# The last network of a two-layer language-model tower: from a loop over pairs of chunks to one unrolled sequence over all eight, with the second layer's lag crossing the chunk borders

## The chip, the cores and the metric

One core of a Trainium2 chip runs the whole program. The metric is the device time of one execution in microseconds (us), a median over runs. The core has five engines with separate instruction streams: TensorE (PE in the profile; PEld is its loading of weights), VectorE (DVE), ScalarE (ACT), GpSimd (POOL) and SyncE (SP, which here only issues transfers). They wait for each other through semaphores.

## The reference

Four residual blocks run one after the other on 4096 tokens of width 128: a token embedding with a landmark attention, a bank of routed experts, a causal attention, and a soft tree of eight experts. Only the last one is touched by the change:

```python
    def _L1_ffn_ref(x, rw, rb, w1, b1, w2, b2):
        flat_x = x.reshape(b * s, dim)                          # 4096 tokens x 128
        leaf_probs = _leaf_probs(flat_x, rw, rb)                # 8 weights for each token
        h = jnp.einsum('nd,edh->neh', flat_x, w1) + b1[None]    # 8 experts x 512 hidden
        h = jax.nn.gelu(h, approximate=False)
        y = jnp.einsum('neh,ehd->ned', h, w2) + b2[None]
        out = jnp.einsum('ned,ne->nd', y, leaf_probs)
        return out.reshape(b, s, dim)
    ...
    h = h + _L1_ffn_ref(_layernorm(h, axis=-1), L1_ffn_rw, L1_ffn_rb, L1_ffn_w1, L1_ffn_b1, L1_ffn_w2, L1_ffn_b2)
```

All of it is float32.

## The kernel before

The tokens stand in columns: `xnT` (normalised) and `hT` (the residual) are 128 features by 4096 tokens. The last network takes them in `NC` = 8 chunks of `CH` = 512 tokens. A chunk has `HK` = 32 hidden blocks (8 experts by 4 blocks of 128 hidden features), and each block k goes through four engines' hands:

1. first product on TensorE (L1585): 128 hidden features by 512 tokens into one of four PSUM banks (`hidden_bank`, three in the tensor low, one in high), counted by `hid_mm`;
2. GELU with bias on ScalarE (L1145) into one of the `HB` = 4 slots of `hid` in `arena_b`, counted by `gelu_done`;
3. weighting on VectorE (L980): times the expert's probability for each token, which stands broadcast to all partitions in `pbc` (two halves in `arena_a`, 2 MB each, one for each chunk in turn), counted by `weighed`;
4. second product on TensorE (L1593), `LAG1` = 3 blocks behind the first, summed in PSUM bank 3 or 4 over the 32 blocks, counted by `used`. The biases of the second layer enter the same sum as a product with 8 rows (L1589).

In the trace one such product is two records of PE with two weight loads, each with a slot of its own.

When a chunk's 32 second products are done, VectorE adds the residual out of PSUM into `yT` (L983), TensorE turns `yT` in four transposes into bank 5 (L1599), ScalarE copies that to `yout` (L1149), and SP stores it to the output (L461), 256 KB. Then TensorE begins the next chunk.

What sets the order: nothing but the order in which each engine's code is written. All four engines run a loop `Fori(0, NC // 2)` whose body is two chunks (s = 0 and 1), so at every second border the engines jump back. Inside a chunk TensorE goes through k = 0 to 34: the first product of block k while k < 32, the second product of block k - 3 from k = 3 on. So the last three steps of a chunk hold second products only, and its first three hold first products only.

SP fills `pbc` from `leaf_rows`, a tensor in HBM into which the probabilities were stored. Since the loop's body is the same for all its rounds, it always loads two chunks ahead. For chunks 8 and 9, which don't exist, `leaf_rows` holds a copy of the first two chunks (L454), and the code behind the loop waits for these loads too:

```python
            for s in range(2):
                sp.wait_ge(yout_stored[s], 16 * (NC // 2 + 1))
                sp.wait_ge(pbc_loaded[s], 16 * (NC // 2 + 1))
```

Of the kernel before, what the change touches and what calls it, by code (L numbers as in the profile page):

```python
# [5 lines left out]
F32 = mybir.dt.float32  # L6
# [7 lines left out]
P = 128  # L14
# [65 lines left out]
HB = 4  # L80
HK = E * KF

# [24 lines left out]
def tower(nc, a):  # L107
    with ExitStack() as ctx:
# [156 lines left out]
        leaf_rows = nc.dram_tensor("leaf_rows", [E, N + 2 * CH], F32, kind="Internal")  # L265
# [72 lines left out]
        def hidden_bank(m):  # L338
            return bank[(0, 1, 2, 6)[m % 4]]

        def leaf_rows2(c):
            return leaf_rows.ap()[:, bass.ds(c * CH, CH)].partition_broadcast(P)
# [4 lines left out]
        def _(sp):  # L347
# [101 lines left out]
            def load_weights(c, s):  # L449
                sp.dma_start(pbc[:, s], leaf_rows.ap()[:, bass.ds(c * CH, CH)].partition_broadcast(P)).then_inc(pbc_loaded[s], 16)  # L450
            load_weights(0, 0)
            sp.wait_ge(leafT_copied, NC)
            sp.dma_start(leaf_rows.ap()[:, CH:N], leafT[:, CH:N]).then_inc(leaf_stored, 16)
            sp.dma_start(leaf_rows.ap()[:, N:N + 2 * CH], leafT[:, 0:2 * CH]).then_inc(leaf_stored, 16)  # L454
            sp.wait_ge(leaf_stored, 48)
            load_weights(1, 1)
            with sp.Fori(0, NC // 2) as i:
                for s in range(2):

                    sp.wait_ge(yout_ready, i * 2 + (s + 2))  # L460
                    sp.dma_start(a["out"].rearrange("(c t p) d -> c p t d", t=TC, p=P)[bass.ds(i * 2 + s, 1)].rearrange("c p t d -> (c p) t d"),  # L461
                                 yout[:, s]).then_inc(yout_stored[s], 16)

                    if s == 0:
                        sp.wait_ge(weighed, (i * 2 + 1) * HK)
                        sp.dma_start(pbc[:, 0], leaf_rows2(i * 2 + 2)).then_inc(pbc_loaded[0], 16)
                    else:
                        sp.wait_ge(weighed, (i * 2 + 2) * HK)
                        sp.dma_start(pbc[:, 1], leaf_rows2(i * 2 + 3)).then_inc(pbc_loaded[1], 16)
            for s in range(2):  # L470
                sp.wait_ge(yout_stored[s], 16 * (NC // 2 + 1))
                sp.wait_ge(pbc_loaded[s], 16 * (NC // 2 + 1))
# [77 lines left out]
        def _(dve):  # L550
# [422 lines left out]
            with dve.Fori(0, NC // 2) as i:  # L973
                for s in range(2):
                    dve.wait_ge(pbc_loaded[s], (i + 1) * 16)
                    for k in range(HK):
                        n = i * (2 * HK) + (s * HK + k)
                        dve.wait_ge(gelu_done, n + (1 + 4))
                        h = hid[:, (s * HK + k) % HB, :]
                        nc.vector.tensor_tensor(h, h, pbc[:, s, k // KF, :], ALU.mult).then_inc(weighed, 1)  # L980
                    dve.wait_ge(used, i * (2 * HK) + ((s + 1) * HK + HB))
                    dve.wait_ge(yT_mm, i * 2 + (s + 1))
                    nc.vector.tensor_tensor(yT, bank[3 + s], hT[:, bass.ds((i * 2 + s) * CH, CH)], ALU.add).then_inc(yT_ready, 1)  # L983
# [10 lines left out]
        def _(act):  # L994
# [139 lines left out]
            act.sem_inc(gelu_done, 4)  # L1134
            act.sem_inc(yout_ready, 1)
            for s in range(2):
                act.sem_inc(yout_stored[s], 16)
            with act.Fori(0, NC // 2) as i:
                for s in range(2):
                    for k in range(HK):  # L1140
                        m = s * HK + k
                        n = i * (2 * HK) + m
                        act.wait_ge(hid_mm, n + 1)
                        act.wait_ge(used, n + 1)
                        nc.scalar.activation(hid[:, m % HB, :], hidden_bank(m), ACT.Gelu,  # L1145
                                             bias=fb1[:, k // KF, k % KF:k % KF + 1]).then_inc(gelu_done, 1)
                    act.wait_ge(yT_mm, i * 2 + (s + 2))
                    act.wait_ge(yout_stored[s], (i + 1) * 16)
                    nc.scalar.copy(yout[:, s], bank[5].rearrange("p (t d) -> p t d", t=TC)).then_inc(yout_ready, 1)  # L1149
# [39 lines left out]
        def _(pe):  # L1189
# [385 lines left out]
            pe.sem_inc(used, HB)  # L1575
            pe.sem_inc(yT_mm, 1)
            with pe.Fori(0, NC // 2) as i:
                for s in range(2):
                    xc = xnT[:, bass.ds((i * 2 + s) * CH, CH)]
                    for k in range(HK + LAG1):  # L1580
                        m = s * HK + k
                        n = i * (2 * HK) + m
                        if k < HK:
                            pe.wait_ge(gelu_done, n + 1)
                            nc.tensor.matmul(hidden_bank(m), f1[:, k // KF, (k % KF) * P:(k % KF + 1) * P], xc,  # L1585
                                             start=True, stop=True).then_inc(hid_mm, 1)
                        if k == 0:

                            nc.tensor.matmul(bank[3 + s], fb2, leafT[:, bass.ds((i * 2 + s) * CH, CH)], start=True, stop=False)  # L1589
# [88 lines left out]
```

## Time and profile before

| | |
|---|---|
| runs | 1879.82, 1880.6, 1882.05 us; median 1880.6 |
| profiled execution | 1879.0 us, its span in the trace 1877.1 us, mean granted TensorE clock 0.954 |
| busy over the span | PE 92%, PEld 50%, DVE 53%, ACT 44%, POOL 9% |
| last network | from 1401.8 us to the span's end |

Times in the rows are in us from the span's start, unless marked ns. A row of the timeline gives the start, the time from the first record's start to the last one's end, the engine, the line, what is written and read, and how many records it merges; in brackets stands the idle time before it and what ended it. Matmul records overlap: their ends are modelled, and the pace is read from their starts. SPq, PEldq and the like are the sequencers of the engines.

### The profile page before, as it was taken

To read this page: it belongs to the slowest core of one execution; us is meant where nothing else is said; L and a number is where in the kernel's file an instruction comes from. 1 tells how busy PE (TensorE), PEld (TensorE's weight loads), DVE (VectorE), ACT (ScalarE), POOL (GpSimd) and SP (SyncE) were. 2 spreads that over 40 slices of the span, in tenths; PEclk is the share of its full clock that TensorE was granted. 3 is DMA by queue.
4 is the path that set the end of the run, shared out by engine and by line. 5 is a ranking of instruction groups with operands and counts; after the bars stand their busy time and mean duration, and the time that the engine had idled before them with its cause. 6 is when DMAs were issued, how large, how long until landed. Compare 5 with 4: busy or idle time off the path is not lost.

```text
span 1877.1 us, 28041 instructions
## 1 busy us (share of the span) xinstructions
PE 1719.7 (92%) x8860; PEld 937.7 (50%) x8861; DVE 988.0 (53%) x2047; ACT 833.7 (44%) x1727; POOL 162.3 (9%) x153
## 2 busy tenths in 40 slices
PE   6698879999969994889999999999899999999997
PEld 3693655555458883523444444443354444444443
DVE  7551456634324443688787877774144333333332
ACT  4125323324325552425666666666623343433432
POOL 0000000000471425440000000000000000000000
PEclk9799999999989997858999999999979999999998
DMA  6000000005022321230101010102011111101111
GB/s 213 1 1 1 1 6 1 1 1 213 28 87 68 85 75 49 87 128 25 35 18 35 18 35 18 35 2 91 1 52 43 51 50 50 36 14 50 50 50 50
DMA packets 69328, 87.23 MB, mean 46 GB/s; under 512 B 9557, under 2 KB 51802, under 8 KB 68074
## 3 DMA queue, kind: packets, MB, share of 16 engines
q1 hardware_dynamic: 65138, 77.61, 12.9%
q0 software_dynamic: 4096, 8.40, 1.5%
q8 instruction: 55, 0.90, 0.2%
q14 instruction: 39, 0.32, 0.1%
HBM read 62.55 MB, written 23.23 MB: 46 GB/s over the span
## 4 chain that ended last, share of the span: by engine, by line
PE 83%; DVE 6%; POOL 3%; ACT 3%; issue 3%; DMA 1%; SPq 0%; DVEq 0%; ACTq 0%; POOLq 0%
PE high L1508 10%; PE low L1585 9%; PE low L1473 6%; PE low L1593 6%; PE high L1593 6%; PE low L1406 4%; PE high L1415 4%; PE high L1490 4%; PE high L1585 3%; PE low L1231 2%; DVE arena_c L938 2%; PE high L1321 2%; PE low L1490 2%; PE high L1516 2%; PE high L502 2%
## 5 line engine op out<-in xcount | busy, mean ns | idle before, releaser
L938 DVE TENSOR_REDUCE arena_c<-low 128x1 f32<-128x512 f32 (+3 forms) x640 | 351.0, 601 | 93.3 <-PE low L1473 70.0
L980 DVE TENSOR_TENSOR arena_b<-arena_b,arena_a 128x512 f32<-128x512 f32 x256 | 177.0, 692 | 263.3 <-ACT arena_b L1145 258.5
L1128 ACT ACTIVATE arena_c<-high 128x512 f32<-128x512 f32 (+3 forms) x426 | 212.7, 539 | 79.7 <-PE high L1490 42.1
L1473 PE MATMUL low<-arena_a 96*128 96x512 bf16 (+3 forms) x640 | 235.8, 377 | 9.0 <-DMA arena_a<-qk_parts 6.7
L1145 ACT ACTIVATE arena_b<-low,arena_b 128x512 f32<-128x512 f32 x192 | 132.0, 687 | 184.5 <-PE low L1585 184.5
L1585 PE MATMUL low<-xnT,arena_a 128*128 x384 | 196.0, 595 | 1.4 <-DVE arena_c L972 1.4
L1508 PE MATMUL high<-arena_c,arena_b 128*32 128x512 f32 (+3 forms) x1280 | 189.7, 540 | 1.2
L1128 ACT ACTIVATE arena_c<-low 128x512 f32<-128x512 f32 x214 | 115.5, 540 | 88.3 <-PE low L1493 65.2
L1490 PE MATMUL high<-arena_a 99*128 99x512 bf16 (+3 forms) x426 | 146.6, 350 | 4.5 <-ACT arena_c L1128 4.5
L1090 ACT ACTIVATE arena_b<-low,arena_b 128x128 f32<-128x128 f32 x320 | 91.5, 368 | 111.5 <-PE low L1406 111.5
L1473 PEld LDWEIGHTS low<-arena_a 96*128 96x128 bf16 x640 | 63.4, 99 | 154.8 <-DVE arena_c L938 104.4
L1593 PE MATMUL low<-arena_b,arena_a 128*128 128x512 f32 x256 | 128.9, 592 | 0.0
L1593 PE MATMUL high<-arena_b,arena_a 128*128 128x512 f32 x256 | 128.8, 592 | 0.0
L1585 PEld LDWEIGHTS low<-xnT,arena_a 128*128 128x128 f32 x384 | 71.7, 190 | 92.4 <-issue 88.6
L1163 POOL DMA_INDIRECT xbuf<-arena_b x64 | 62.5, 976 | 436.7 <-DVE arena_b L810 417.5
L1415 PE MATMUL high<-arena_a,arena_b 128*128 x640 | 93.0, 289 | 0.2 <-ACT arena_b L1090 0.2
L1406 PE MATMUL low<-arena_b 128*128 128x128 f32 x640 | 91.0, 286 | 0.7
L1406 PEld LDWEIGHTS low<-arena_b 128*128 128x128 f32 x640 | 79.1, 194 | 8.1 <-issue 3.3
L1415 PEld LDWEIGHTS high<-arena_a,arena_b 128*128 128x128 f32 x640 | 78.6, 191 | 4.6 <-issue 0.4
L1593 PEld LDWEIGHTS low<-arena_b,arena_a 128*128 128x128 f32 x256 | 48.6, 190 | 61.5 <-issue 60.5
L1593 PEld LDWEIGHTS high<-arena_b,arena_a 128*128 128x128 f32 x256 | 48.6, 190 | 61.2 <-issue 61.2
L1490 PE MATMUL low<-arena_a 99*128 99x512 bf16 x214 | 75.1, 351 | 2.8 <-ACT arena_c L1128 2.8
(271 smaller groups left out, 2409.2 us busy)
## 6 DMA issues: line engine op xcount, KB each, us to landing
arena_a<-leaf_rows SPq DMA_DIRECT2D x10, 2048.0 KB, 9.2
arena_a<-in_w SPq DMA_DIRECT2D x4, 2048.0 KB, 18.5
qk_parts<-arena_b SPq DMA_DIRECT2D x16, 384.0 KB, 3.8
arena_a<-qk_parts SPq DMA_DIRECT2D x32, 192.0 KB
xbuf<-arena_b SPq DMA_DIRECT2D x2, 2560.0 KB, 21.6
arena_b<-xbuf SPq DMA_DIRECT2D x80, 64.0 KB, 1.8
ybuf<-arena_b SPq DMA_DIRECT2D x80, 64.0 KB
arena_a<-qk_parts SPq DMA_DIRECT2D x32, 128.0 KB
```

The costliest lines, as they stand in the source:

```text
L938: nc.vector.tensor_reduce(pm[:, v % 2, qt, s:s + 1], bank[n % SB][:, 0:w], X, ALU.max).then_inc(s1_read, 1)
L980: nc.vector.tensor_tensor(h, h, pbc[:, s, k // KF, :], ALU.mult).then_inc(weighed, 1)
L1090: nc.scalar.activation(hb[:, s % 2, q, :], bank[2 + s % 2][:, q * P:(q + 1) * P], ACT.Gelu, bias=b1s[:, s, q:q + 1]).then_inc(hb_ready, 1)
L1128: nc.scalar.activation(PT[n % WR][:, q0:CH], bank[SB + n % SB][:, q0:CH], ACT.Exp).then_inc(exp_done, 1)
L1145: nc.scalar.activation(hid[:, m % HB, :], hidden_bank(m), ACT.Gelu, bias=fb1[:, k // KF, k % KF:k % KF + 1]).then_inc(gelu_done, 1)
L1406: last = nc.tensor.matmul(bank[2 + s % 2][:, q * P:(q + 1) * P], w1s[:, s % 2, q * P:(q + 1) * P], xbT[:, s % 2, :], start=True, stop=True)
L1415: last = nc.tensor.matmul(bank[4 + s % 2][:, 0:P], hb[:, s % 2, q, :], w2[:, bass.ds(e, 1), q, :].rearrange("p e d -> p (e d)"), start=(q ...
L1473: last = nc.tensor.matmul(out[:, 0:w], QS[0:KS_ROWS, u % RING, qt * P:(qt + 1) * P], KS[0:KS_ROWS, u % RING, CH * s:CH * s + w], start=Tru ...
L1490: last = nc.tensor.matmul(out[:, q0:CH], KS[0:KROWS, u % RING, j * P:(j + 1) * P], QS[0:KROWS, u % RING, i * CH + q0:(i + 1) * CH], start= ...
L1508: nc.tensor.matmul(bank[6 + m % 2][32 * g:32 * g + 32, q0:CH], V1[:, (u // H1) * TB + j, u % H1, :], PT[n % WR][:, q0:CH], start=(j < 4 if ...
L1585: nc.tensor.matmul(hidden_bank(m), f1[:, k // KF, (k % KF) * P:(k % KF + 1) * P], xc, start=True, stop=True).then_inc(hid_mm, 1)
L1593: last = nc.tensor.matmul(bank[3 + s], f2[:, q // KF, q % KF, :], hid[:, (m - LAG1) % HB, :], start=False, stop=(q == HK - 1))
```

## The change

The loops of all four engines become straight code over n = 0 to 255 (`NH` = 8 times 32). TensorE's second product of block n - 3 is issued at step n whether or not that block belongs to the chunk of n. The residual's sum stands at step k = 3 of the next chunk on VectorE (`ADD1` - 1), the transposes at step k = 5 on TensorE and the copy at step k = 5 on ScalarE (`TURN1`); the bias product stands right before a chunk's first second product, at k = 3, where it stood behind the first product of k = 0. `hid` has six slots instead of four. SP loads each `pbc` once, eight loads in place of ten; the padding of `leaf_rows`, its store and the waits for the two last loads are gone. The semaphores' head starts (`sem_inc`) give way to conditions in the code.

```diff
 LAG1 = 3
-HB = 4
+HB = 6
 HK = E * KF
+NH = NC * HK
+ADD1 = LAG1 + 1
+TURN1 = LAG1 + 2
...
# SP
-            load_weights(0, 0)
+            def load_weights(c):
+                if c >= 2:
+                    sp.wait_ge(weighed, (c - 1) * HK)
+                sp.dma_start(pbc[:, c % 2], leaf_rows.ap()[:, c * CH:(c + 1) * CH].partition_broadcast(P)).then_inc(pbc_loaded[c % 2], 16)
+            load_weights(0)
             sp.wait_ge(leafT_copied, NC)
             sp.dma_start(leaf_rows.ap()[:, CH:N], leafT[:, CH:N]).then_inc(leaf_stored, 16)
-            sp.dma_start(leaf_rows.ap()[:, N:N + 2 * CH], leafT[:, 0:2 * CH]).then_inc(leaf_stored, 16)
-            sp.wait_ge(leaf_stored, 48)
-            load_weights(1, 1)
-            with sp.Fori(0, NC // 2) as i:
-                for s in range(2):
...
-                    sp.wait_ge(yout_ready, i * 2 + (s + 2))
...
-                    if s == 0:
-                        sp.wait_ge(weighed, (i * 2 + 1) * HK)
-                        sp.dma_start(pbc[:, 0], leaf_rows2(i * 2 + 2)).then_inc(pbc_loaded[0], 16)
-                    else:
-                        sp.wait_ge(weighed, (i * 2 + 2) * HK)
-                        sp.dma_start(pbc[:, 1], leaf_rows2(i * 2 + 3)).then_inc(pbc_loaded[1], 16)
+            sp.wait_ge(leaf_stored, 32)
+            load_weights(1)
+            for c in range(NC):
+                if c + 2 < NC:
+                    load_weights(c + 2)
+                sp.wait_ge(yout_ready, c + 1)
+                sp.dma_start(a["out"].rearrange("(c t p) d -> c p t d", t=TC, p=P)[c], yout[:, c % 2]).then_inc(yout_stored[c % 2], 16)
             for s in range(2):
-                sp.wait_ge(yout_stored[s], 16 * (NC // 2 + 1))
-                sp.wait_ge(pbc_loaded[s], 16 * (NC // 2 + 1))
+                sp.wait_ge(yout_stored[s], 16 * (NC // 2))
...
# VectorE (its loop of before is left out here)
+            for n in range(NH + ADD1):
+                c, k = divmod(n, HK)
+                if n < NH:
+                    if k == 0:
+                        dve.wait_ge(pbc_loaded[c % 2], 16 * (c // 2 + 1))
+                    dve.wait_ge(gelu_done, n + 1)
+                    h = hid[:, n % HB, :]
+                    nc.vector.tensor_tensor(h, h, pbc[:, c % 2, k // KF, :], ALU.mult).then_inc(weighed, 1)
+                if c > 0 and k == ADD1 - 1:
+                    y = c - 1
+                    dve.wait_ge(used, HK * c)
+                    if y > 0:
+                        dve.wait_ge(yT_mm, y)
+                    nc.vector.tensor_tensor(yT, bank[3 + y % 2], hT[:, y * CH:(y + 1) * CH], ALU.add).then_inc(yT_ready, 1)
...
# ScalarE (likewise)
+            for n in range(NH + TURN1 + 1):
+                c, k = divmod(n, HK)
+                if n < NH:
+                    act.wait_ge(hid_mm, n + 1)
+                    if n >= HB:
+                        act.wait_ge(used, n - HB + 1)
+                    nc.scalar.activation(hid[:, n % HB, :], hidden_bank(n), ACT.Gelu,
+                                         bias=fb1[:, k // KF, k % KF:k % KF + 1]).then_inc(gelu_done, 1)
+                if c > 0 and k == TURN1:
+                    y = c - 1
+                    act.wait_ge(yT_mm, y + 1)
+                    if y >= 2:
+                        act.wait_ge(yout_stored[y % 2], 16 * (y // 2))
+                    nc.scalar.copy(yout[:, y % 2], bank[5].rearrange("p (t d) -> p t d", t=TC)).then_inc(yout_ready, 1)
...
# TensorE (likewise)
+            for n in range(NH + TURN1 + 1):
+                c, k = divmod(n, HK)
+                if n < NH:
+                    if n >= 4:
+                        pe.wait_ge(gelu_done, n - 3)
+                    nc.tensor.matmul(hidden_bank(n), f1[:, k // KF, (k % KF) * P:(k % KF + 1) * P], xnT[:, c * CH:(c + 1) * CH],
+                                     start=True, stop=True).then_inc(hid_mm, 1)
+                if LAG1 <= n < NH + LAG1:
+                    y, q = divmod(n - LAG1, HK)
+                    if q == 0:
+                        if y >= 2:
+                            pe.wait_ge(yT_ready, y - 1)
+                        nc.tensor.matmul(bank[3 + y % 2], fb2, leafT[:, y * CH:(y + 1) * CH], start=True, stop=False)
+                    pe.wait_ge(weighed, n - LAG1 + 1)
+                    nc.tensor.matmul(bank[3 + y % 2], f2[:, q // KF, q % KF, :], hid[:, (n - LAG1) % HB, :],
+                                     start=False, stop=(q == HK - 1)).then_inc(used, 1)
+                if c > 0 and k == TURN1:
+                    y = c - 1
+                    pe.wait_ge(yT_ready, y + 1)
+                    if y > 0:
+                        pe.wait_ge(yout_ready, y)
```

TensorE at the first border, before. L1593 are second products, L1599 the transposes, L1585 first products, L1589 the bias product; an ISA or REGISTER_ALU row is the sequencer's work for the loop's counters.

```order
L1593 MATMUL low<-arena_b,arena_a 128x512 [waits weighed] x4
L1596 REGISTER_ALU
L1599 MATMUL high<-ident,arena_b 128x128 [waits yout_ready,yT_ready]
L1599 MATMUL high<-ident,arena_b 128x128 x3
L1584 REGISTER_ALU
L1585 ISA [waits gelu_done]
L1585 MATMUL low<-xnT,arena_a 128x512
L1589 REGISTER_ALU
L1589 MATMUL high<-arena_c,arena_b 128x512
L1584 REGISTER_ALU
L1585 MATMUL low<-xnT,arena_a 128x512 [waits gelu_done]
```

The same border after the change, where L1573 are first products, L1582 second ones, L1580 the bias product and L1590 the transposes:

```order
L1582 MATMUL low<-arena_b,arena_a 128x512 [waits weighed]
L1573 MATMUL high<-xnT,arena_a 128x512 [waits gelu_done]
L1580 MATMUL high<-arena_c,arena_b 128x512
L1582 MATMUL high<-arena_b,arena_a 128x512 [waits weighed]
L1573 MATMUL low<-xnT,arena_a 128x512 [waits gelu_done]
L1582 MATMUL high<-arena_b,arena_a 128x512 [waits weighed]
L1573 MATMUL low<-xnT,arena_a 128x512 [waits gelu_done]
L1582 MATMUL high<-arena_b,arena_a 128x512 [waits weighed]
L1590 MATMUL high<-ident,arena_b 128x128 [waits yT_ready]
L1590 MATMUL high<-ident,arena_b 128x128 x3
L1573 MATMUL low<-xnT,arena_a 128x512 [waits gelu_done]
```

First and second products now go on in turn across the border, the bias product has moved down to the new chunk's first second product, and the transposes stand between two pairs of products, two steps below it.

SP at the end of its code, before. L461 is the output's store, L469 the load of `pbc` for a chunk two ahead, and the last row holds the waits behind the loop.

```order
L460 REGISTER_ALU
L461 ISA [waits yout_ready]
L461 DMA out_h<-arena_b 128x4x128
L468 REGISTER_ALU
L469 ISA [waits weighed]
L469 DMA arena_a<-leaf_rows 128x8x512
L457 REGISTER_ALU
L457 COMPARE_AND_BRANCH
L108 UNCONDITIONAL_BRANCH [waits yout_stored1,pbc_loaded1,pbc_loaded0,yout_stored0]
```

SP's end after, where L452 loads `pbc` and L462 stores the output:

```order
L452 DMA arena_a<-leaf_rows 128x8x512 [waits weighed]
L462 DMA out_h<-arena_b 128x4x128 [waits yout_ready]
L452 DMA arena_a<-leaf_rows 128x8x512 [waits weighed]
L462 DMA out_h<-arena_b 128x4x128 [waits yout_ready] x3
L111 UNCONDITIONAL_BRANCH [waits yout_stored1,yout_stored0]
```

No load stands behind the last stores, and the last row waits for stores alone.

ScalarE at the start of the network, before (L1132 is the tree's sigmoid, L1145 the GELU):

```order
L1132 ACT_TABLE_LOAD
L1132 ACTIVATE arena_b<-arena_b 128x224 [waits node_ready]
L1138 UNCONDITIONAL_BRANCH [waits loaded3]
L1138 ISA
L1145 ACT_TABLE_LOAD [waits used]
L1145 ACTIVATE arena_b<-low,arena_b 128x512 [waits hid_mm]
L1143 REGISTER_ALU
L1145 ACTIVATE arena_b<-low,arena_b 128x512 [waits used,hid_mm]
```

The same place after:

```order
L1127 ACT_TABLE_LOAD
L1127 ACTIVATE arena_b<-arena_b 128x224 [waits node_ready]
L1135 ACT_TABLE_LOAD [waits hid_mm]
L1135 ACTIVATE arena_b<-low,arena_b 128x512 [waits loaded3]
L1135 ACTIVATE arena_b<-low,arena_b 128x512 [waits hid_mm] x2
```

The load of the GELU's table waited for TensorE's early increment of `used` and now waits for the first product (`hid_mm`).

## Rows read from the trace of the kernel before

**Rows 1.** The page: the engines' shares of the chain that ended last.
```profile
PE 83%; DVE 6%; POOL 3%; ACT 3%; issue 3%; DMA 1%; SPq 0%; DVEq 0%; ACTq 0%; POOLq 0%
```

**Rows 2.** Busy time by stage: length, busy of PE, PEld, DVE, ACT, POOL; clock; DMA.
```profile
1406.70:1864.90 458.20, 450.27 (x1060) 196.70 (x1059) 181.81 (x263) 181.86 (x263) 0.00 (x0) 1.00 0.14 41
```

**Rows 3.** TensorE around the third chunk border: start, us, what, records.
```profile
1563.89 1.02 PE L1593 MATMUL low<-arena_b,arena_a 128*128 128x512 f32 x2
...
1570.76 3.60 PE L1593 MATMUL low<-arena_b,arena_a 128*128 128x512 f32 x8
1575.35 0.66 PE L1599 MATMUL high<-ident,arena_b 128*128 128x128 f32 x4 [1.00 <-DVE arena_b L983]
1575.84 1.02 PE L1585 MATMUL low<-xnT,arena_a 128*128 x2
1576.80 1.12 PE L1589 MATMUL high<-arena_c,arena_b 8*128 x2
1577.85 1.98 PE L1585 MATMUL low<-xnT,arena_a 128*128 x4
...
1580.53 1.02 PE L1593 MATMUL high<-arena_b,arena_a 128*128 128x512 f32 x2
```

**Rows 4.** TensorE at the border before it, where the loop jumps back.
```profile
1517.31 0.66 PE L1599 MATMUL high<-ident,arena_b 128*128 128x128 f32 x4 [0.99 <-DVE arena_b L983]
1517.91 1.12 PE L1585 MATMUL low<-xnT,arena_a 128*128 x2
1518.96 1.12 PE L1589 MATMUL low<-arena_c,arena_b 8*128 x2
```

**Rows 5.** The loop's own instructions on TensorE: min/median/max ns.
```profile
L1577 PEldq COMPARE_BRANCH  x4: 76/208/215, 1517.4 to 1865.0; - x4
```

**Rows 6.** ScalarE and VectorE around the border of rows 3.
```profile
1570.96 0.69 ACT L1145 ACTIVATE arena_b<-high,arena_b 128x512 f32<-128x512 f32 x1 [1.03 <-PE high L1585]
...
1571.68 0.69 DVE L980 TENSOR_TENSOR arena_b<-arena_b,arena_a 128x512 f32<-128x512 f32 x1 [1.03 <-ACT arena_b L1145]
...
1574.61 0.69 DVE L983 TENSOR_TENSOR arena_b<-low,hT 128x512 f32<-128x512 f32 x1 [2.24 <-PE low L1593]
...
1576.12 0.59 ACT L1149 COPY arena_b<-high 128x512 f32<-128x512 f32 x1 [4.48 <-PE high L1599]
```

**Rows 7.** TensorE in unrolled code of the first attention: products, transposes, products.
```profile
210.42 3.60 PE L1261 MATMUL low<-xnT,arena_b 128*128 128x512 f32 x8
213.85 0.60 PE L1270 MATMUL high<-ident,arena_c 128*128 128x128 f32 x4
214.29 1.06 PE L1280 MATMUL high<-arena_a,arena_c 128*128 128x128 f32 x8
```

**Rows 8.** The queue on SP, its last two DMAs.
```profile
1866.32 0.38 SPq L461 DMA_DIRECT2D out_h<-arena_b  x1
1866.95 0.39 SPq L469 DMA_DIRECT2D arena_a<-leaf_rows  x1
```

**Rows 9.** What SP waited for from 1860 us on: total, times, longest.
```profile
SPq L472 <- DMA arena_a<-leaf_rows: 7.8, 1, 7.8
SPq L471 <- DMA out_h<-arena_b: 1.4, 1, 1.4
```

**Rows 10.** The eight output stores, from issue to landing.
```profile
DMA to landing us min/median/max: 2.4/2.5/2.7
```

**Rows 11.** The network's start: table load, first GELU, first weighting, first second-layer product.
```profile
1401.34 1.28 ACT L1145 ACT_TABLE_LOAD   x1 [9.33 <-PEq L1575]
...
1402.98 0.69 ACT L1145 ACTIVATE arena_b<-low,arena_b 128x512 f32<-128x512 f32 x1 [0.36 <-PE low L1585]
...
1405.98 2.50 DVE L980 TENSOR_TENSOR arena_b<-arena_b,arena_a 128x512 f32<-128x512 f32 x4 [4.82 <-DMA arena_a<-leaf_rows]
...
1406.73 1.12 PE L1593 MATMUL low<-arena_b,arena_a 128*128 128x512 f32 x2
```

**Rows 12.** Fetches of program code from 700 to 1300 us: packets, MB, share.
```profile
q8 instruction: 27, 0.44, 0.3%
```

More of the change, by code:

```diff
@@ L264, in tower @@
         leaf3 = arena_b[:, 5632:5632 + NT * 8].rearrange("p (t i) -> p t i", i=8)
-        leaf_rows = nc.dram_tensor("leaf_rows", [E, N + 2 * CH], F32, kind="Internal")
+        leaf_rows = nc.dram_tensor("leaf_rows", [E, N], F32, kind="Internal")
         loaded, tok_loaded, loaded0, zeroed = sem("loaded"), [sem(f"tok_loaded{b}") for b in range(B)], sem("loaded0"), sem("zeroed")
@@ L339, in hidden_bank @@
             return bank[(0, 1, 2, 6)[m % 4]]
-        def leaf_rows2(c):
-            return leaf_rows.ap()[:, bass.ds(c * CH, CH)].partition_broadcast(P)
         blk = ctx.enter_context(nc.Block())
@@ L972, in _ @@
                 nc.vector.tensor_copy(leafT[:, c * CH:(c + 1) * CH], bank[1 + c % 2][0:E, :]).then_inc(leafT_copied, 1)
[L973 to L983, printed above, removed]
+            for n in range(NH + ADD1):
[12 more added lines that the diff above has]
+                    nc.vector.tensor_tensor(yT, bank[3 + y % 2], hT[:, y * CH:(y + 1) * CH], ALU.add).then_inc(yT_ready, 1)
         def ot_copy(act, u, i):
@@ L1133, in _ @@
             act.wait_ge(loaded3, 16 * (4 + 4))
[L1134 to L1149, printed above, removed]
+            for n in range(NH + TURN1 + 1):
[12 more added lines that the diff above has]
+                    nc.scalar.copy(yout[:, y % 2], bank[5].rearrange("p (t d) -> p t d", t=TC)).then_inc(yout_ready, 1)
         @blk.gpsimd
@@ L1574, in _ @@
             pe.wait_ge(loaded5, 16 * 2)
[L1575 to L1589, printed above, removed]
-                        if k >= LAG1:
-                            q = k - LAG1
-                            pe.wait_ge(weighed, n + (1 - LAG1))
-                            last = nc.tensor.matmul(bank[3 + s], f2[:, q // KF, q % KF, :], hid[:, (m - LAG1) % HB, :],
-                                                    start=False, stop=(q == HK - 1))
-                            last.then_inc(used, 1)
-                    pe.wait_ge(yT_ready, i * 2 + s + 1)
-                    pe.wait_ge(yout_ready, i * 2 + (s + 1))
```

4 lines of the change are left out of this document (removed).

## Prediction

> **What bounds the kernel now.** I read the page's chain first: 83% of the span is TensorE's, and only 3% is "issue", time in which no wait is shown [rows 1]. The last network begins at 1401.8 us. By stage, TensorE is busy for 450.27 of the 458.20 us from 1406.7 to 1864.9 at a granted clock of 1.00, the 2.4 GHz level, while VectorE and ScalarE are busy for 182 us each [rows 2]. So in this network only TensorE's stream of products counts, with whatever stands between two products. The timeline of TensorE gives its pace: eight products lie between the starts 1563.89 and 1570.76, 0.859 us each [rows 3].
>
> Next I looked for places off that pace. There are two kinds: the chunk borders, and the end, where no engine works any more and the span goes on for over 10 us [rows 8, 9].
>
> **A border.** The merged row of the last four second products starts at 1570.76; at 0.859 us each their slots end at 1574.20. The transposes start at 1575.35, after the residual's sum [rows 3, 6]: 1.15 us without a product. The profile writes 1.00 there, because it draws a matmul's end later than its slot's. The four transposes take 0.49 us of slot (1575.35 to 1575.84). From there to the first second product at 1580.53 are 4.69 us for five products, four first ones and the bias product; five at the pace would be 4.30, so 0.39 are lost around the bias product, whose neighbours start 0.96 and 1.05 us apart [rows 3].
>
> **A border with a jump back** costs more: transposes to bias product take 1.65 us (1517.31 to 1518.96) against 1.45 in rows 3, so 0.20 [rows 3, 4]. TensorE's compare-and-branch takes 208 ns in the median [rows 5], the same size. Three borders have one.
>
> **The change, part by part.**
> *Borders.* At seven borders TensorE has first products to issue while VectorE makes the sum. The question is whether all partners come in time. A first product starting at 1569.90 is followed by its GELU at 1570.96 and its weighting at 1571.68, done at 1572.37 [rows 6]: about 2.5 us after its start. (1569.90 is one slot of 0.859 before 1570.76 in rows 3.) Its second product comes three blocks later, some 3 x 1.72 + 0.86 = 6.0 us after it, so 3.5 us are spare. The last second product of a chunk now ends before the first product of k = 3 starts; the sum stands behind k = 3's weighting, so it starts about 2.5 us after that first product and ends at 3.2. The transposes stand behind k = 5's second product. Between k = 3's first product and them are seven products, one of them the bias product: about 6.4 us. So 3.2 us are spare, and the wait of the transposes ends nothing. Queued behind the sum on VectorE is k = 4's weighting, whose GELU ends only some 1.7 us after k = 3's did, so it waits for ScalarE as now. On ScalarE the copy of 0.59 us [rows 6] stands behind k = 5's GELU and ahead of k = 6's. The transposes' result starts it 0.77 us after they start (1575.35 to 1576.12), so it is over after 1.36; k = 6's first product starts 0.49 after the transposes and is ready to be read 1.06 later, at 1.55. It just fits, and even a late GELU there has 3.5 us of cover.
> Saved: 7 x 1.15 = 8.05 us. The transposes themselves remain, at 0.49; in the unrolled first attention four of them between products take 0.44 (213.85 to 214.29), and start right at the end of eight records at the pace [rows 7], so a dense stream does not make them dearer. The 0.39 around the bias product remain, since it still stands between 128-row products. Bounds: if the transposes' weights lost twice what a change to and from the bias product loses at one side, 0.2, a border would keep 0.4 of its 1.15, and 5.25 would be saved. If the 0.39 came from the loop's register work, eight of them, 3.1 us, would go too.
> *Jumps.* 3 x 0.20 = 0.6 us.
> The Trainium skill's page "Advanced Engine Details and Errata" (section Control Flow Timing) has a compare-and-branch at about 108 ns. By that, three would give 0.3 instead of 0.6; the median row and the difference of the two borders both say 0.2 each, and they decide.
> *The end.* SP issues the last store at 1866.32 and the load of the chunk that doesn't exist at 1866.95 [rows 8]. Behind the loop it waits 1.4 us for the store and then 7.8 us for that load [rows 9]. A store takes 2.4 to 2.7 us to land [rows 10], so about 1868.9; the load ends about 1876.7, and the span 0.4 later. Both loads for chunks that don't exist go, and nothing else is left behind the store: 7.8 us saved. Bounds: 7.4, if the rest of the program's end takes a little longer without cover, and 8.0, with SP's counter and branch work gone too.
> *The start.* The weights for chunk 0 land at 1405.98, the weighting begins then, and the first second product at 1406.73 [rows 11]. This load is issued at the same place as before. TensorE has its four first products and the bias product ahead of it in both kernels, so starting a little earlier, without head starts and loop set-up, gains nothing. The GELU table's load of 1.28 us waited for nothing on the path before and ended before the first GELU at 1402.98; now it comes behind the first product. That GELU then ends about 1.28 later, 1402.98 + 1.28 + 0.69 = 1404.95, which is 1.0 us before the weights land. So zero; if the cover were gone it would cost 1.28. The three table loads at the jumps back go too; they hid behind the first products.
> *The rest.* Two more slots of `hid`, one store of 32 KB fewer and static addresses: no engine of this stage waits for them, zero.
>
> **Sum.** 8.05 + 0.6 + 7.8 = 16.45 us. The span goes from 1877.1 to about 1860.6, the profiled execution's own time from 1879.0 to 1862.6. The median of the runs stands 1.6 above that execution, so I forecast 1880.6 - 16.45 = 1864.1 us, 0.9% less.
>
> **The rivals.**
> *The borders give nothing.* The sum or the copy comes late at its new place, or the transposes in the stream open a gap as large as the old one. For it: the copy fits by only 0.2 us. Against it: the 3.2 us and 3.5 us above. Then only 0.6 + 7.8 are saved: 1872.2. 6%.
> *The end gives nothing.* That is the case if something other than the load fills the last 8 us. Against it: SP's wait of 7.8 names the load. Then 8.65 are saved: 1871.9. 5%.
> *The loss around the bias product goes as well*, since the register work ahead of it is gone. For it: each first product of before has such work ahead. Against it: the other first products have it too and keep the pace, so it looks like the change from 128 rows to 8. Then 19.5 are saved: 1861.1. 10%.
> *Slower: program fetches.* The straight code of eight chunks must be fetched where a loop of two was. The unrolled attention fetched 27 packets of 16 KB each (0.44 MB) in 600 us on one of two code queues [rows 12], or 21 in 465 us. If each stopped TensorE for as long as a small transfer takes to land, 2.5 us [rows 10], that is 52 us, less the 16.45: 1916. It decides from 0.8 us a fetch on. Against it: all "issue" time of the chain is 3% of the span, though most of it is unrolled [rows 1]. 3%.
> The Trainium skill's page "Runtime: NRT & Kernel Launch" (section Instruction fetch mechanics) holds that crossing a 16 KiB block is mostly hidden and that it is a taken branch out of the loaded blocks that stalls. By that, this rival falls and the jumps gain at least what I count; the 0.20 at a jump agrees in sign, and no row shows a crossing by itself.
> *The change does nothing*, gains and losses cancelling: 1880. 2%.
>
> **How the numbers follow.** The forecast has the remaining 74%. Its own range takes the bounds: at least 5.25 + 0.6 + 7.4 = 13.25 saved, at most 8.05 + 0.35 for cheaper transposes + 0.6 + 8.0 = 17.0, and about 1 us either way for medians that lie between 1879.8 and 1882.1: 1862.5 to 1868.2. The third rival extends it down to 1860.5. The two at 1872 stay outside, with the slow ones: 16 in 100. A difference under 0.2%, 3.8 us, is about what a measurement of this kernel can't tell from no change. All gaining cases are beyond it, so faster has 95%, no change 2%, slower 3%.
>
> **What the profile after would show.** Transposes with no idle time ahead, and the start of one to the next 55 + 0.86 + 0.39 + 0.49 = 56.7 us apart instead of 57.8 and 58.0; the sum on VectorE waiting for neither; four transposes in 0.44 to 0.49; the first second product still at about 1406.7 behind the landing of `pbc`; one GELU table load; the last store landing 2.5 us after its issue and the span ending 0.4 later. The forecast is wrong if TensorE shows a gap at the transposes or at the first product behind them, if the pace is above 0.859, or if SP's last wait is not the store's.

## The result

The median fell from 1880.19 us (6 runs, 1876.39 to 1882.05) to 1870.09 us (6 runs, 1865.42 to 1871.9); the ratio is 0.9939, with a 95% interval of 0.9925 to 0.9953. The direction was right. The forecast, 1864.1 with a range of 1860.5 to 1868.2, promised 16 us; 10 came.

The profiled execution took 1865.42 us, the fastest of its six. The page's header, its line of busy times and its chain look much as before the change, with 2% of DMA in the chain where 1% stood [rows 1]:

```profile
span 1863.1 us, 27132 instructions
...
PE 1717.6 (92%) x8860; PEld 937.2 (50%) x8861; DVE 987.6 (53%) x2047; ACT 829.5 (45%) x1724; POOL 163.0 (9%) x153
...
PE 83%; DVE 6%; POOL 3%; ACT 3%; issue 3%; DMA 2%; SPq 0%; DVEq 0%; ACTq 0%; POOLq 0%
```

Two executions differ ahead of the changed code too: the first store into `leaf_rows` is issued at 1391.41 us here and at 1395.39 before, a difference of 4 us in code that is the same. In the twelve other runs below the same store stands anywhere between 1393.13 and 1398.68, so this is chance. So I measure from that store to the span's end: 481.71 us before, 471.69 after, 10.02 less. That agrees with the gain of the medians, 10.1, and it can be taken apart.

**The border.** TensorE's timeline at the third border, which answers to [rows 3]:

```profile
1575.85 1.02 PE L1573 MATMUL low<-xnT,arena_a 128*128 128x512 f32 x2
...
1577.57 1.02 PE L1573 MATMUL high<-xnT,arena_a 128*128 128x512 f32 x2
1578.52 1.12 PE L1580 MATMUL high<-arena_c,arena_b 8*128 8x512 f32 x2
1579.57 1.13 PE L1582 MATMUL high<-arena_b,arena_a 128*128 128x512 f32 x2
1580.54 1.02 PE L1573 MATMUL low<-xnT,arena_a 128*128 128x512 f32 x2
...
1583.11 1.02 PE L1582 MATMUL high<-arena_b,arena_a 128*128 128x512 f32 x2
1583.97 0.60 PE L1590 MATMUL high<-ident,arena_b 128*128 128x128 f32 x4
1584.40 1.02 PE L1573 MATMUL low<-xnT,arena_a 128*128 128x512 f32 x2
```

No idle time stands ahead of the transposes; they take 0.43 us (1583.97 to 1584.40). From one group of transposes to the next it is 56.62 us at every border, 57.8 and 58.0 before. The 0.40 us around the bias product are still there: the four starts from 1577.57 on stand 0.95, 1.05 and 0.97 apart. The weight loads at that place:

```profile
1578.52 0.29 PEld L1580 LDWEIGHTS high<-arena_c,arena_b 8*128 8x128 f32 x2 [0.76 <-issue]
1579.57 0.30 PEld L1582 LDWEIGHTS high<-arena_b,arena_a 128*128 128x128 f32 x2 [0.76 <-issue]
1580.11 0.19 PEld L1573 LDWEIGHTS low<-xnT,arena_a 128*128 128x128 f32 x1 [0.24 <-issue]
```

The weights of the first product at 1580.54 are loaded from 1580.11 on, 0.43 us ahead of it. Those of the bias product, and of the second product behind it, are loaded only when these products themselves start (1578.52, 1579.57).

ScalarE at the first border, where the copy had to fit between two GELUs (compare [rows 6]):

```profile
1470.07 0.69 ACT L1135 ACTIVATE arena_b<-low,arena_b 128x512 f32<-128x512 f32 x1 [1.03 <-PE low L1573]
1471.36 0.59 ACT L1142 COPY arena_b<-high 128x512 f32<-128x512 f32 x1 [0.61 <-PE high L1590]
1472.22 0.69 ACT L1135 ACTIVATE arena_b<-low,arena_b 128x512 f32<-128x512 f32 x1 [0.28 <-PE low L1573]
```

The copy (L1142) starts 0.63 us after the transposes, whose start is 1470.73, and is done 0.28 us before the next GELU can begin, which then waits for TensorE as always.

**The end.** TensorE and SP at the last store, and SP's last wait for data; this answers to [rows 8, 9]:

```profile
1859.05 0.66 PE L1590 MATMUL high<-ident,arena_b 128*128 128x128 f32 x4 [0.78 <-DVE arena_b L978]
...
1860.35 0.37 SPq L462 DMA_DIRECT2D out_h<-arena_b  x1
```

```profile
SPq L464 <- DMA out_h<-arena_b: 1.9, 1, 1.9
```

From the last transposes to the end are now 4.05 us, where 12.22 stood (1864.88 to 1877.1).

**The start** is where the forecast broke. SP's first two issues, then all engines up to the first second products, then the landing times of the eight loads of `pbc`; this answers to [rows 11]:

```profile
1391.41 0.29 SPq L446 DMA_DIRECT2D leaf_rows<-arena_c  x1
1392.87 0.39 SPq L452 DMA_DIRECT2D arena_a<-leaf_rows  x1
```

```profile
1397.24 2.84 PE L1573 MATMUL low<-xnT,arena_a 128*128 128x512 f32 x6 [0.77 <-DVE arena_c L964]
...
1398.44 1.28 ACT L1135 ACT_TABLE_LOAD   x1 [10.42 <-PE low L1573]
...
1400.87 1.12 PE L1580 MATMUL low<-arena_c,arena_b 8*128 8x512 f32 x2
...
1407.34 2.50 DVE L972 TENSOR_TENSOR arena_b<-arena_b,arena_a 128x512 f32<-128x512 f32 x4 [10.16 <-DMA arena_a<-leaf_rows]
...
1408.08 2.08 PE L1582 MATMUL low<-arena_b,arena_a 128*128 128x512 f32 x2 [6.09 <-DVE arena_b L972]
...
1409.95 1.91 PE L1573 MATMUL low<-xnT,arena_a 128*128 128x512 f32 x2
...
1411.66 0.90 PE L1582 MATMUL low<-arena_b,arena_a 128*128 128x512 f32 x1
```

```profile
DMA to landing us min/median/max: 14.3/14.5/16.1
```

The load of 2 MB takes 14.3 to 16.1 us to land, where the ten loads of its kind took 9.0 to 10.7 before the change. The first one starts VectorE's work 14.47 us after its issue, where it was 9.10 (1396.88 to 1405.98). Its form has not changed: the DMA queue moved 1048 packets of over 2 KB around it, and 1064 before, when the dropped store of 32 KB stood there too. TensorE has its four first products and the bias product behind it at 1401.99 and stands for 6.09 us. The stretches around that (columns as in [rows 2]) show what follows:

```profile
1401.90:1408.10 6.20, 0.11 (x2) 0.02 (x1) 0.76 (x2) 0.26 (x1) 0.00 (x0) 0.79 0.80 156
1408.10:1412.00 3.90, 3.90 (x5) 1.83 (x6) 1.74 (x3) 0.10 (x1) 0.00 (x0) 0.50 0.57 158
1412.00:1416.00 4.00, 4.00 (x10) 1.69 (x9) 1.39 (x2) 1.67 (x3) 0.00 (x0) 0.97 0.81 167
```

Behind the wait the granted clock is 0.50, the 1.2 GHz level, for 3.9 us, and a product takes 1.7 to 1.9 us instead of 0.86.

The account, profile against profile, all in us:

| piece | forecast | measured |
|---|---|---|
| first store of `leaf_rows` to first second product | 0 | 11.34 to 16.67: +5.33 |
| lower clock behind the wait | 0 | +2.08 |
| borders and jumps, from the first second product to the last transposes, at full clock | -8.65 | 458.15 to 448.89: -9.26 |
| last transposes to the end | -7.8 | 12.22 to 4.05: -8.17 |
| sum | -16.45 | -10.02 |

448.89 is that stretch in the runs below in which TensorE doesn't wait for `pbc` and no lower clock follows (pitch17k, pitch18k, split16k, split20k; 448.90 in pitch18k_timed). In the changed kernel it is 450.97, and the difference is the clock's 2.08.

### The profile page after: what moved, and what is told of

It is laid out like the page before. It is cut to its first block, busy times and chain, and to the rows that moved or that the text cites. A ratio compares the mean times of both kernels' runs of the same rounds, so it can differ in the third digit from the quotient of the medians.

```text
span 1863.1 us, 27132 instructions
## 1 busy us (share of the span) xinstructions
PE 1717.6 (92%) x8860; PEld 937.2 (50%) x8861; DVE 987.6 (53%) x2047; ACT 829.5 (45%) x1724; POOL 163.0 (9%) x153
## 3 DMA queue, kind: packets, MB, share of 16 engines
q1 hardware_dynamic: 63042, 73.38, 13.7%
## 4 chain that ended last, share of the span: by engine, by line
PE 83%; DVE 6%; POOL 3%; ACT 3%; issue 3%; DMA 2%; SPq 0%; DVEq 0%; ACTq 0%; POOLq 0%
PE high L1501 10%; PE low L1573 9%; PE low L1466 6%; PE low L1582 6%; PE high L1582 6%; PE low L1399 4%; PE high L1408 4%; PE high L1483 4%; PE high L1573 3%; PE low L1224 2%; DVE arena_c L930 2%; PE high L1314 2%; PE low L1483 2%; PE high L1509 2%; PE high L494 2%
## 5 line engine op out<-in xcount | busy, mean ns | idle before, releaser
L1573 PE MATMUL low<-xnT,arena_a 128*128 128x512 f32 x384 | 196.8, 595 | 0.8 <-DVE arena_c L964 0.8
L1582 PE MATMUL low<-arena_b,arena_a 128*128 128x512 f32 x256 | 132.4, 599 | 6.1 <-DVE arena_b L972 6.1
L1582 PE MATMUL high<-arena_b,arena_a 128*128 128x512 f32 x256 | 130.6, 594 | 0.0
L1573 PEld LDWEIGHTS low<-xnT,arena_a 128*128 128x128 f32 x384 | 72.6, 191 | 89.8 <-issue 88.7
L1582 PEld LDWEIGHTS low<-arena_b,arena_a 128*128 128x128 f32 x256 | 48.8, 192 | 69.1 <-issue 61.4
L1582 PEld LDWEIGHTS high<-arena_b,arena_a 128*128 128x128 f32 x256 | 48.3, 190 | 62.3 <-issue 61.4
## 6 DMA issues: line engine op xcount, KB each, us to landing
arena_a<-leaf_rows SPq DMA_DIRECT2D x8, 2048.0 KB, 14.5
```

Source lines behind the costliest of these rows:

```text
L1573: nc.tensor.matmul(hidden_bank(n), f1[:, k // KF, (k % KF) * P:(k % KF + 1) * P], xnT[:, c * CH:(c + 1) * CH], start=True, stop=True).then ...
L1582: nc.tensor.matmul(bank[3 + y % 2], f2[:, q // KF, q % KF, :], hid[:, (n - LAG1) % HB, :], start=False, stop=(q == HK - 1)).then_inc(used, 1)
```

## The experiments

Medians of the kernel before differ a little from chip to chip, so ratios are compared. Theory A: the diff's one-line edit of `leaf_rows` from `[E, N + 2 * CH]` to `[E, N]` puts the rows of that HBM tensor 16384 bytes apart instead of 20480, and so makes every load of `pbc` slow; the first one is not hidden. This line is not in the excerpt of the diff ahead of the prediction, whose text only names the padding. The theory's rivals stand in the expectations.

**pitch20k**

```diff
-        leaf_rows = nc.dram_tensor("leaf_rows", [E, N], F32, kind="Internal")
+        leaf_rows = nc.dram_tensor("leaf_rows", [E, N + 2 * CH], F32, kind="Internal")
```

> The changed kernel, with one edit: the rows of leaf_rows in HBM stand 20480 bytes apart again instead of 16384 (the two added chunks of each row are never written nor read). Theory A (the distance of the rows sets the load's speed): the eight 2 MB loads of pbc land in 9.1 to 9.7 us as before the change instead of 14.3 to 16.1, TensorE's wait of 6.1 us ahead of the first second product shrinks to under 1 us and the slow clock behind it goes, so the span from the first store into leaf_rows to the end falls from 471.7 us to about 465.3, and the median is 16 us below the kernel before, near 1864. Theory B (the load is slower because the copy of two chunks is not stored any more, or because the straight code issues it in another form): loads stay at 14.4 us, median stays near 1870. Theory C (a whim of those executions): either landing time may appear, and the two kernels' medians agree.

Measured: 1863.46 us (4 runs) beside 1879.41, ratio 0.9908 (0.9891 to 0.9924). Loads land in 8.7 to 9.7 us. The profile from the first store to the end has 466.16 us. Its start:

```profile
1396.51 0.40 SPq L452 DMA_DIRECT2D arena_a<-leaf_rows  x1
...
1403.85 1.12 PE L1580 MATMUL low<-arena_c,arena_b 8*128 8x512 f32 x2
...
1405.90 2.50 DVE L972 TENSOR_TENSOR arena_b<-arena_b,arena_a 128x512 f32<-128x512 f32 x4 [5.74 <-DMA arena_a<-leaf_rows]
1406.64 0.50 PEld L1582 LDWEIGHTS low<-arena_b,arena_a 128*128 128x128 f32 x2 [2.50 <-DVE arena_b L972]
...
1408.51 1.75 PE L1573 MATMUL low<-xnT,arena_a 128*128 128x512 f32 x2
```

Theory A holds, B and C fall: one declaration accounts for 5.53 us of the profile (471.69 to 466.16). But the expectation had the wait under 1 us, no lower clock and 465.3. TensorE still waits 1.68 us here, and products at the lower clock follow: the stretch from the first second product to the last transposes takes 450.54 us, 1.65 above the 448.89. So the start isn't free even at 20480.

**flat16k**

```diff
-        leaf_rows = nc.dram_tensor("leaf_rows", [E, N], F32, kind="Internal")
+        leaf_flat = nc.dram_tensor("leaf_rows", [E * (N + 2 * CH)], F32, kind="Internal")
+        leaf_view = leaf_flat.ap()[0:E * N].rearrange("(e n) -> e n", n=N)
...
```

In the stores and the loads `leaf_view` takes the place of `leaf_rows.ap()`.

> The changed kernel with leaf_rows as large as before the change (163840 bytes), but its rows still 16384 bytes apart. If the distance of the rows is what counts (theory A), loads land in 14.4 us and the time is that of the changed kernel, near 1870. If it is the tensor's size, and with it the place of whatever is allocated behind it, loads land in 9.2 us and the time is near 1864.

Measured: 1869.58 us beside 1879.41, ratio 0.9943 (0.9926 to 0.9959), loads 14.4 to 15.7 us, TensorE's wait 6.2 us. The distance of the rows counts, not the tensor's size.

**before_pitch32k** (the kernel before, `[E, 2 * N]`)

> The kernel before with one edit: rows of leaf_rows 32768 bytes apart instead of 20480. Theory A, if it holds for powers of two or multiples of 16384 in general: loads land in 14 us or more, the first second product waits some 5 us longer, with slow clock behind it 1 us more, and the last load ends the span 5 us later: 11 us slower than before, near 1891. Theory B: unchanged, 1880.

Measured: 1890.49 us beside 1879.41, ratio 1.0052 (1.0032 to 1.0072). Loads of 14.2 to 15.9 us appear in the looped kernel too. The first second product waits 4.1 us. This wait can't be compared with the 6.1 of the changed kernel, since here the granted clock was at 0.50 from 1404 to 1406 already, and the first products before the wait took 1.6 us each. And SP's last wait, 7.8 in [rows 9], is now:

```profile
SPq L472 <- DMA arena_a<-leaf_rows: 12.6, 1, 12.6
```

So neither the straight code nor the dropped store makes the loads slow.

**split16k**

```diff
-            load_weights(0)
+            sp.dma_start(pbc[:, 0, 0:1], leaf_rows.ap()[0:1, 0:CH].partition_broadcast(P)).then_inc(pbc_first, 16)
+            sp.dma_start(pbc[:, 0, 1:E], leaf_rows.ap()[1:E, 0:CH].partition_broadcast(P)).then_inc(pbc_loaded[0], 16)
...
-                    if k == 0:
+                    if n == 0:
+                        dve.wait_ge(pbc_first, 16)
+                    elif n == KF or (c > 0 and k == 0):
                         dve.wait_ge(pbc_loaded[c % 2], 16 * (c // 2 + 1))
```

> The changed kernel, rows still 16384 bytes apart, but chunk 0's load of pbc split in two: expert 0's row (256 KB) with a semaphore of its own, then the other seven. If the cost at the start is the wait for the whole slow load, the first weighting starts some 3 us after the issue instead of 14.4; but expert 1's weighting (block 4) still needs the rest, so the wait moves there and is shortened by the products that fit before it, four second ones and about four first ones, 6 us: the network's time falls by about 5 to 6 us against the changed kernel, to near 1865. If the wait were not what costs, it stays near 1870.

Measured: 1859.54 us beside 1879.41, ratio 0.9886 (0.9869 to 0.9902): 10 us below the changed kernel, with loads as slow as there. The timeline of its start:

```profile
1397.23 0.35 SPq L454 DMA_DIRECT2D arena_a<-leaf_rows  x1
...
1397.63 0.43 SPq L455 DMA_DIRECT2D arena_a<-leaf_rows  x1
...
1404.88 2.50 DVE L976 TENSOR_TENSOR arena_b<-arena_b,arena_a 128x512 f32<-128x512 f32 x4 [3.35 <-ACT arena_b L1139]
...
1406.27 1.13 PE L1586 MATMUL low<-arena_b,arena_a 128*128 128x512 f32 x2
...
1411.76 1.90 DVE L976 TENSOR_TENSOR arena_b<-arena_b,arena_a 128x512 f32<-128x512 f32 x3 [4.38 <-DMA arena_a<-leaf_rows]
...
1413.24 1.02 PE L1586 MATMUL low<-arena_b,arena_a 128*128 128x512 f32 x2
```

The large part lands 14.1 us after its issue, at 1411.76, and the second product that needs it is due only at 1413.24 by TensorE's own pace: the wait is gone, not moved. My figure of 5 to 6 us had left it partly in place, and had left out the lower clock, which doesn't appear here. The other seven loads took 14.3 to 15.9 us, and from the first second product to the last transposes it is 448.89 us, as with fast loads: the 14 us cost nothing once the first chunk is under way.

**split20k** (pitch20k and split16k together)

> Both mends of the start: rows 20480 bytes apart, and expert 0's row of chunk 0 loaded first with a semaphore of its own. TensorE then waits for ScalarE's and VectorE's first block alone, as in split16k, where the network's later loads of 14 us were hidden anyway. If only the wait at the start counts, it equals split16k, 1859.5; if the slow loads also cost something inside the chunks, it is faster than that.

Measured: 1861.68 us beside 1881.63, ratio 0.9886 (0.9871 to 0.9902), the same as split16k. From the first store to the end it is 463.22 us, against 463.44 there. Slow loads cost nothing inside the chunks.

**old_borders** (pitch20k with the order at the borders put back; TensorE's part is shown, VectorE's and ScalarE's go with it)

```diff
-            for n in range(NH + TURN1 + 1):
-                c, k = divmod(n, HK)
+            for c in range(NC):
+                for k in range(HK + LAG1):
...
+                pe.wait_ge(yT_ready, c + 1)
+                if c > 0:
+                    pe.wait_ge(yout_ready, c)
                 for t in range(TC):
```

> Straight code with rows of leaf_rows 20480 bytes apart (the kernel pitch20k), but the order at the chunk borders put back: the second products of a chunk are all issued, VectorE's sum, the transposes and the copy follow, and only then the next chunk's first product. If the borders are worth what the prediction said, seven gaps of 1.15 us come back: 8 us slower than pitch20k, near 1871.5, with transposes 57.8 us apart. If crossing the borders gave nothing, it stays near 1863.5.

Measured: 1871.63 us beside 1881.63, ratio 0.9945 (0.9931 to 0.9958), against 0.9908: 7 us. The third border on TensorE:

```profile
1571.64 3.60 PE L1576 MATMUL low<-arena_b,arena_a 128*128 128x512 f32 x8
1576.02 0.66 PE L1582 MATMUL high<-ident,arena_b 128*128 128x128 f32 x4 [0.79 <-DVE arena_b L975]
1576.51 2.74 PE L1569 MATMUL low<-xnT,arena_a 128*128 128x512 f32 x6
```

The last four second products' slots end at 1575.07, so the gap is 0.95 us, not 1.15, and groups of transposes stand 57.62 us apart. From the first second product to the last transposes it is 455.92 us at full clock, 7.03 more than the 448.89. The other 0.2 of the old gap belonged to the loop, even at borders without a jump; that it was the register work ahead of the transposes is likely, but no run takes that out alone.

**tail_load** (pitch20k with one load of `pbc` issued behind the last store, and waited for)

> pitch20k with one 2 MB load of pbc put back behind the last store, and waited for. If that load alone made the old end, SP waits some 7.8 us for it behind the store's landing and the time is 1871.3; if the end had been long for another reason, 1863.5.

Measured: 1871.45 us beside 1881.63, ratio 0.9941 (0.9927 to 0.9954), 6.2 us above pitch20k's; the two ratios are uncertain by 0.0014 and 0.0016, so the 7.8 lie within it. SP's last wait for data:

```profile
SPq L467 <- DMA arena_a<-leaf_rows: 9.9, 1, 9.9
```

The profile gives all of SP's stand to the load here, where the kernel before had 1.4 us for the store and 7.8 for the load [rows 9]. From the last transposes to the end it is 12.59 us, where pitch20k has 4.02 and the kernel before 12.22. The load alone makes the old end.

**pitch16k64, pitch17k, pitch18k, pitch24k**: the changed kernel with other distances of the rows, one execution each, so their loads are compared and not their times.

> The changed kernel with rows of leaf_rows 16448 bytes apart, 64 more than in the slow form. If only a distance that is a multiple of 16384 bytes makes the load slow, it lands in 9.2 us. If rows must lie apart by more than that modulo 16384 (because each descriptor reads 2 KB of a row), it stays near 14.4 us, or comes in between.

> The changed kernel with rows of leaf_rows 17408 bytes apart (1 KB more than in the slow form). Known so far: 16384, 16448 and 32768 are slow (14.4 to 14.8 us), 20480 is fast (9.2). If rows need to differ by half a descriptor's 2 KB, the loads land near 9.2 us; if by more, they stay near 14.5 or come in between.

> The same with rows 18432 bytes apart, 2 KB more than in the slow form. If it is enough that the pieces of 2 KB of the eight rows, taken modulo 16384, don't lie on each other, the loads land near 9.2 us. If the distance must be a whole 4 KB modulo 16384, they stay above 12.

> The same with rows 24576 bytes apart: 8192 more than 16384. The eight rows fall on two places modulo 16384 instead of one (and 20480 on four). If the speed goes with the number of such places, the loads land between 9.2 and 14.4 us; if any distance that is no multiple of 16384 is good once the pieces don't overlap, near 9.2.

| rows apart, bytes | kernel | load lands, min to max us | wait of the first second product, us |
|---|---|---|---|
| 16384 | after, flat16k | 14.3 to 16.1 | 6.1, 6.2 |
| 16448 | pitch16k64 | 14.1 to 16.4 | 6.6 |
| 17408 | pitch17k | 7.2 to 8.0 | none |
| 18432 | pitch18k | 7.3 to 7.5 | none |
| 20480 | pitch20k, tail_load | 8.7 to 10.2 | 1.7, 1.6 |
| 20480 | old_borders | 9.1 to 10.4 | 0.9 |
| 24576 | pitch24k | 13.7 to 15.2 | 6.6 |
| 32768 | before_pitch32k | 14.2 to 15.9 | 4.1 |

1 KB and 2 KB more than 16384 are not only enough, they beat the 20480 of before; 64 bytes do nothing, and 24576 is as slow as 16384. My guess for 24576 that speed goes with the number of places modulo 16384 is not borne out as such, since two places were no better than one. It isn't ruled out either: at 20480 the eight pieces fall on four such places and at 18432 on eight, and the loads take 9.2 and 7.3 us in the median. No run tests whether 16384 is the right modulus.

**pitch18k_timed**

> The kernel pitch18k again (the changed kernel with rows of leaf_rows 18432 bytes apart), now timed, as the version to keep. In its first look the loads of pbc landed in 7.3 us and TensorE waited neither for them nor at a lower clock behind them. So it should be as far below the kernel before as the two kernels with the split load, ratio 0.9886, 21 us, and 4 to 5 us below pitch20k.

Measured: 1860.02 us (4 runs, 1857.22 to 1861.85) beside 1880.94, ratio 0.9892 (0.9874 to 0.991). Its loads:

```profile
DMA to landing us min/median/max: 7.1/7.4/7.5
```

With one changed number, `[E, N + CH]`, it beats the kernel before and the changed one. Against pitch20k it is 3 us in the ratios, not the 4 to 5 expected, and less than their intervals can separate; the profiles have 462.85 and 466.16 us from the first store to the end.

## Why the prediction was wrong, and where it was right

*The start* is the step that failed, the term that the sum has at zero. It said: "This load is issued at the same place as before", and from the landing at 1405.98 it concluded zero. The issue was indeed at the same place (1.46 us after the first store in the profile after, 1.49 before). But I counted the edit of `leaf_rows` under "one store of 32 KB fewer and static addresses", and took the duration of a load whose source had been laid out anew from rows of the old layout. That duration went from 9.1 to 14.5 us. The start cost 5.33 us until the first second product and 2.08 us of lower clock, 7.4 us together. Nothing covered the load, because TensorE had run out of products that don't need the weights. flat16k and pitch20k name the cause, the distance of the rows; split16k shows that the wait, not the slow load in itself, is what costs.

Not all of the 7.4 us is the layout's. pitch20k, with the rows as far apart as before, still pays 0.26 and 1.65 of them, so a second sentence of the same step failed as well: "starting a little earlier, without head starts and loop set-up, gains nothing". TensorE's first product stood 4.95 us behind the load's issue in the kernel before, 4.37 in the changed one and 3.71 in pitch20k (3.7 to 4.4 in all straight kernels, and 3.95 and 3.76 in two executions of the same one). Before, the weights landed 0.75 us ahead of the first second product (1405.98 and 1406.73), about what VectorE's first block needs (1407.34 to 1408.08 in the changed kernel), and TensorE was just through with the products ahead of it: the zero had no margin. Whoever starts earlier waits for the same landing, and in these runs a longer wait had a price in clock: the five runs without a wait show no lower clock behind the start, nor does old_borders with 0.9 us, while the six straight kernels with a wait of 1.6 us or more lose 1.65 to 2.9. So the layout explains 5.5 us of the 7.4, and 1.9 come with the earlier start. That the median of pitch20k comes so near to the forecast (15.95 us saved of 16.45) is luck in part: its profile saves 15.55, as the 1.9 are half paid for by borders and end, which gave 1.0 more than forecast. Of the three signs of being wrong that the prediction names (a gap at the transposes, a slower pace, another last wait of SP) none came; the start isn't among them.

Why such distances make the load slow is argued, not shown. All 128 partitions read the same eight rows at the same columns, so what lies that distance apart is read over and over together. The Trainium skill's page "DMA: Bandwidth & Descriptors" (section Latency and other measured facts) tells of row pitches in HBM at large powers of two that halve the rate, supposes channel aliasing, and reports that a few KiB of padding cure it while 192 bytes don't. It has this for copies between HBM tensors with 128 rows of 16 KiB, only from 2 MiB on, and finds about the full rate at 512 KiB; here, in a broadcast of eight pieces, 16 KiB are slow already, and the measurement decides on that. That a little padding doesn't help and more does agrees: 64 bytes against 1 KB. No run here tests the aliasing itself.

*Borders.* Right: 8.05 + 0.6 forecast, 9.26 measured. The division was off: of the 1.15 us at each border, 0.95 is the wait for the sum and 0.2 the loop's own (old_borders). The surplus of 0.6 is 7 x 0.06 for cheaper transposes, and 0.2 for the last chunk's gap, which went from 1.14 to 0.95. The transposes in the dense stream took the 0.44 that [rows 7] had shown, and not the 0.49 that I kept in the sum. No partner came late.

*The rival of the bias product* fell: its 0.40 us remain in code without any register work. The weight loads shown above lose their lead exactly where the rows of weights change from 128 to 8 and back, which fits the reason that the prediction gave; no run varies the rows.

*The end.* Right: 7.8 forecast, 8.17 measured, and tail_load puts the old end back with one load.

*The slower rival*, fetches of program code, fell: four times as many chunks in the code, 14 packets of code fetched in the last network instead of 5, and the pace is 0.859 us to the last one.

*The table load* did move behind the first product (1398.44), and was covered as said. *The profiled execution* was no measure of the level: it was the fastest of its six, and the median stood 4.7 us above it.

## What to carry to other kernels

When a diff changes the shape of a tensor in HBM, ask for the distance between the rows that one transfer reads, and take no duration of that transfer from the old layout: padding that was there for another reason may have been what kept it fast. A transfer that is hidden in seven of eight chunks must be costed in the eighth, where the pipeline starts, and a wait of TensorE there costs more than its length if its clock has fallen. If the transfer lands just when it is needed, making the engine ahead of it start earlier gains nothing and can lose. A small first piece with a semaphore of its own took this wait away at both distances tried (split16k, split20k).

## What the runs showed of the hardware

- A load that broadcasts eight 2 KB pieces to 128 partitions, 2 MB in all, lands in 7.1 to 8.0 us with the pieces' rows 17408 or 18432 bytes apart, in 8.7 to 10.7 at 20480, and in 13.7 to 16.4 at 16384, 16448, 24576 and 32768.
- TensorE that had stood for 6.1 us came back at a granted clock of 0.50 and kept it for 3.9 us; in pitch20k the product behind a wait of 1.7 us took 1.87 us instead of 0.86; in old_borders, behind 0.9 us, it took 0.96 at a clock of 1.00.
- The wait isn't all there is to the clock: in before_pitch32k it fell to 0.50 among the first products, behind a wait of 1.4 us that the kernel before has at the same place without a fall. What sets the fall stays open.
- Four transposes between dense products take 0.43 us of slot; a bias product with 8 rows of weights between products with 128 costs 0.40 us beyond its own slot, in looped and in straight code alike.
